# A masked two-scale 3x3 convolution: one more band by four products, and wider VectorE operations

## What was changed

Band 2, of four row pairs, becomes fast as well. The differences are taken over bands 2 and 3 in one piece and for both kinds: one operation for the inner ones, one for the outer ones. In a plane the odd rows come first, the mask is applied by one operation per kind instead of two, and the difference for M3 has its sign turned, so that both output rows use the same scale. A pair of output rows is one block again; the differences stand before and after the rows of band 1 instead of between them. TensorE waits for both rows of the band two before at once, and for the inner and outer differences apart.

```diff
-    ODD = (H // 2 + 1) * PITCH + 4
-    PLANE = 2 * ODD
+    EVEN = (H // 2 + 1) * PITCH + 4
+    PLANE = 2 * EVEN
...
-    FAST = (3,)
+    FAST = (2, 3)
+    FAST_AT = BAND[FAST[0]][0]
+    FAST_PAIRS = PAIRS - FAST_AT
+    FAST_SUMS = FAST_PAIRS * PITCH + 2
...
                 if fast(n, band):
                     if early(n):
                         pe.wait_ge(s_wT["l"], 3)
-                    pe.wait_ge(s_diff["l"], 2 * fast_index(n, band) + 2)
+                        pe.wait_ge(s_wT["h"], 3)
                     products("l", p, band, "M1")
+                    pe.wait_ge(s_inner, n)
                     products("l", p, band, "M2").then_inc(s_low_inner, 1)
-                    pe.wait_ge(s_out, 2 * g - 3)
+                    pe.wait_ge(s_outer, n)
+                    pe.wait_ge(s_out, 2 * g - 2)
                     products("l", p, band, "M0")
-                    pe.wait_ge(s_out, 2 * g - 2)
                     products("l", p, band, "M3").then_inc(s_low, 1)
...
-                for y, at in ((0, ODD), (1, PITCH)):
-                    nc.vector.tensor_tensor(
-                        rows(plane[k][p][:, :], at + a0 * POOL // 2 * PITCH + 2, PITCH, (a1 - a0) * POOL // 2
-                             ).rearrange("p (a y) w -> p a y w", y=POOL // 2),
...
+                flat = plane[k][p]
+                to = bass.AP(flat.tensor, flat.offset + a0 * POOL // 2 * PITCH + 2,
+                             [list(flat.ap[0]), [PITCH, (a1 - a0) * POOL // 2], [EVEN + PITCH, 2], [1, W]])
+                nc.vector.tensor_tensor(
+                    to, clipped[k][:, elements(q)].rearrange("p (r s w) -> p r s w", s=2, w=W),
+                    mask[k][p][:, a0:a1, :].unsqueeze(2).to_broadcast([P, a1 - a0, POOL, W]),
+                    ALU.mult).then_inc(s_plane[k], 1)
...
+            def inner_differences(n, p):
+                at = FAST_AT * PITCH
+                for k in "lh":
+                    dve.wait_ge(s_plane[k], prepared(n))
+                nc.vector.tensor_tensor(inner[p][:, :, :], planes[p][:, :, at:at + FAST_SUMS],
+                                        planes[p][:, :, EVEN + PITCH + at:EVEN + PITCH + at + FAST_SUMS],
+                                        ALU.subtract).then_inc(s_inner, 1)
+
+            def outer_differences(n, p):
+                at = FAST_AT * PITCH
+                for k in "lh":
+                    dve.wait_ge(s_plane[k], prepared(n))
+                def pick(first, second):
+                    both = planes[p][:, :, :]
+                    return bass.AP(both.tensor, both.offset + at + first,
+                                   [list(both.ap[0]), list(both.ap[1]), [second - first, 2], [1, FAST_SUMS]])
+                nc.vector.tensor_tensor(outer[p][:, :, :, :], pick(PITCH, EVEN), pick(0, EVEN + PITCH), ALU.subtract
+                                        ).then_inc(s_outer, 1)
...
+            def out_rows(n, p, band):
                 g = BANDS * n + band
-                f = fast_index(n, band)
+                common = [shared[band % 2][:, 0:columns(band)] for _ in range(2)]
                 dve.wait_ge(s_shared, g + 1)
...
+                if fast(n, band):
+                    f = fast_index(n, band)
+                    dve.wait_ge(s_high, TILES * g + 2)
+                    for e, scale in enumerate((neg_out_scale, out_scale["h"])):
+                        nc.vector.scalar_tensor_tensor(middle[band][:, e, :], tile(band, "M2"), scale[:, 0:1],
+                                                       common[e], ALU.mult, ALU.add).then_inc(s_middle, 1)
+                    common = [middle[band][:, e, :] for e in range(2)]
+                for e in range(2):
                     dve.wait_ge(s_high, TILES * g + 2 + e)
+                    if fast(n, band):
+                        dve.wait_ge(s_middle, 2 * f + 1 + e)
+                    nc.vector.scalar_tensor_tensor(y_rows(p, band, e), by_rows(tile(band, "AB"[e])),
+                                                   out_scale["h"][:, 0:1], by_rows(common[e]), ALU.mult, ALU.add
                                                    ).then_inc(s_out, 1)
...
                 out_rows(n, p, 0)
                 if ahead > 0:
                     row_sums("h", m, mp)
-                out_row(n, p, 1, 0)
+                    inner_differences(m, mp)
+                out_rows(n, p, 1)
                 if ahead > 0:
-                    differences("l", m, mp, 3)
-                out_row(n, p, 1, 1)
-                if ahead > 0:
-                    differences("h", m, mp, 3)
+                    outer_differences(m, mp)
```

More of the change, by code:

```diff
@@ L78, in conv_program @@
         clipped = {k: sb(f"clipped_{k}", [P, HW], F16) for k in "hl"}
[L79 to L83, removed]
+        planes = [sb(f"planes{p}", [P, 2, PLANE], F16) for p in range(2)]
+        plane = {k: [planes[p][:, j, :] for p in range(2)] for j, k in enumerate("lh")}
+        rowsums = [sb(f"rowsums{p}", [P, 2, SUMS], F16) for p in range(2)]
+        rowsum = {k: [rowsums[p][:, j, :] for p in range(2)] for j, k in enumerate("lh")}
+        outer = [sb(f"outer{p}", [P, 2, 2, FAST_SUMS], F16) for p in range(2)]
+        inner = [sb(f"inner{p}", [P, 2, FAST_SUMS], F16) for p in range(2)]
         halves = [sb(f"halves{p}", [P, BY, POOL // 2 * W], F32) for p in range(2)]
@@ L88, in conv_program @@
         shared = [sb(f"shared{s}", [P, N_MAX], F32) for s in range(2)]
-        upper = sb("upper", [P, N_MAX], F32)
-        lower = sb("lower", [P, N_MAX], F32)
+        middle = {b: sb(f"middle{b}", [P, 2, BAND[b][1] * W], F32) for b in FAST}
         outer_taps = {k: sb(f"outer_taps_{k}", [P, 3, C], F16) for k in "hl"}
@@ L95, in conv_program @@
         wraw = {k: sb(f"wraw_{k}", [P, TAPS, C], F32) for k in "hl"}
-        wint = {k: sb(f"wint_{k}", [P, TAPS, C], I16) for k in "hl"}
+        wint = sb("wint", [P, TAPS, C], I16)
         wq = {k: sb(f"wq_{k}", [P, MATS, C], F16) for k in "hl"}
@@ L143, in conv_program @@
         s_plane = {k: sem(f"plane_ready_{k}") for k in "hl"}
-        s_diff = {k: sem(f"differences_ready_{k}") for k in "hl"}
-        s_upper = sem("upper_ready")
-        s_lower = sem("lower_ready")
+        s_outer = sem("outer_differences_ready")
+        s_inner = sem("inner_differences_ready")
+        s_middle = sem("middle_sums_ready")
         s_neg = sem("neg_out_scale_ready")
@@ L166, in conv_program @@
         PRODUCTS = {"T": ((None, 3),), "A": ((0, 0), (2, G21)), "B": ((1, G01), (3, 6)),
-                    "M1": ((None, GP),), "M2": (("d1-d2", GM),), "M0": (("d0-d2", 0),), "M3": (("d1-d3", 6),)}
+                    "M1": ((None, GP),), "M2": (("d1-d2", GM),), "M0": (("d0-d2", 0),), "M3": (("d3-d1", 6),)}
         def moving(k, p, band, row, dx):
             t0, count = BAND[band]
+            j = "lh".index(k)
             if row == "d1-d2":
-                return rows(inner[k][band][p][:, :], 1 + dx, PITCH, count)
-            if row in ("d0-d2", "d1-d3"):
-                return rows(outer[k][band][p][:, int(row == "d1-d3"), :], 1 + dx, PITCH, count)
+                return rows(inner[p][:, j, :], (t0 - FAST_AT) * PITCH + 1 + dx, PITCH, count)
+            if row in ("d0-d2", "d3-d1"):
+                return rows(outer[p][:, j, int(row == "d0-d2"), :], (t0 - FAST_AT) * PITCH + 1 + dx, PITCH, count)
             if row is None:
-                return rows(rowsum[k][p][:, :], t0 * PITCH + 1 + dx, PITCH, count)
-            return rows(plane[k][p][:, :], row % 2 * ODD + (t0 + row // 2) * PITCH + 1 + dx, PITCH, count)
+                return rows(rowsum[k][p], t0 * PITCH + 1 + dx, PITCH, count)
+            return rows(plane[k][p], (1 - row % 2) * EVEN + (t0 + row // 2) * PITCH + 1 + dx, PITCH, count)
         def columns(band):
@@ L288, in borders @@
                 for k in "lh":
-                    flat = plane[k][p][:, :]
+                    flat = plane[k][p]
                     last = H // 2 * PITCH
[L291 to L294, removed]
+                    sides = bass.AP(flat.tensor, flat.offset + PITCH,
+                                    [list(flat.ap[0]), [EVEN + PITCH, 2], [PITCH, H // 2 - 1], [1, 2]])
+                    for part in (flat[:, 0:2], sides, flat[:, last:EVEN + PITCH + 2],
+                                 flat[:, EVEN + last + PITCH:PLANE]):
                         shape = list(part.shape)
@@ L387, in low @@
                     if new:
-                        pe.wait_ge(s_out, 2 * g - 3)
+                        pe.wait_ge(s_out, 2 * g - 2)
                     products("l", p, band, "A")
-                    if new:
-                        pe.wait_ge(s_out, 2 * g - 2)
                     products("l", p, band, "B").then_inc(s_low, 1)
@@ L397, in high @@
                 if fast(n, band):
-                    if early(n):
-                        pe.wait_ge(s_wT["h"], 3)
-                    pe.wait_ge(s_diff["h"], 2 * fast_index(n, band) + 2)
```

(30 more changed lines are left out.)

## The program it belongs to

```python
pooled = x.reshape(B, C, H // 8, 8, W // 8, 8).mean(axis=(3, 5))
mask = repeat(repeat(pooled >= 0.05, 8, axis=2), 8, axis=3)
x_high = where(mask, x, 1e-5)
x_low = where(mask, 1e-5, x)
y = conv3x3(quant_uint(x_high, scale_high, 8 bits), quant_per_channel(w_high, 8 bits)) \
  + conv3x3(quant_uint(x_low, scale_low, 4 bits), quant_per_channel(w_low, 4 bits))
```

## The kernel as it stood

| what | value |
|---|---|
| median of three runs | 654.63 us |
| lowest and highest | 653.79 and 655.41 us |
| the profiled execution's own time | 652.52 us |
| span of the profile | 650.8 us |
| PE (TensorE matmul) busy | 625.9 us, 96% |
| DVE (VectorE) busy | 545.5 us, 84% |
| ACT (ScalarE) busy | 483.8 us, 74% |
| DMA moved | 152.25 MB, 234 GB/s |

### One profiled run, no edit

How to read it: one execution, slowest core, us unless ns; L and a number is a source line. 1 busy time by engine, 2 the same in 40 slices (tenths; PEclk the granted TensorE clock), 3 DMA queues, 4 the chain that set the end, 5 groups by cost and what they waited for, 6 DMA issues and landing times.

```text
span 650.8 us, 11025 instructions
## 1 busy us (share of the span) xinstructions
PE 625.9 (96%) x3714; PEld 360.6 (55%) x3714; DVE 545.5 (84%) x805; ACT 483.8 (74%) x491; POOL 83.9 (13%) x90
## 2 busy tenths in 40 slices
PE   3779999999999999999999999999999999999996
PEld 1345555555555555555555555555555555555554
DVE  7979988889988888988888898888898888889833
ACT  6669877787787777787778778777777877877542
POOL 3411011111011011011101101101101110100000
PEclk9889999999999999999999999999999999999999
DMA  6488998888987988887888888898888888871122
GB/s 270 149 255 251 287 286 223 249 249 251 281 272 265 283 220 222 260 247 259 284 248 225 236 243 262 269 289 222 220 257 239 269 278 255 225 219 63 79 99 100
DMA packets 48010, 152.25 MB, mean 234 GB/s; under 512 B 2688, under 2 KB 30048, under 8 KB 44032
## 3 DMA queue, kind: packets, MB, share of 16 engines
q1 hardware_dynamic: 14400, 103.95, 41.4%
q0 software_dynamic: 33600, 48.17, 35.9%
HBM read 100.73 MB, written 51.38 MB: 234 GB/s over the span
## 4 chain that ended last, share of the span: by engine, by line
PE 95%; ACT 2%; DVE 1%; DMA 1%; issue 0%; DVEq 0%; SPq 0%
PE psum L357 95%; DMA wraw_l<-w_low 1%; ACT rounded_h L471 0%; ACT psum L506 0%; ACT wT_l L488 0%; DVE pooled L645 0%; PE psum L343 0%; DVE w_max_l L599 0%; ACT wT_h L488 0%; DVE ybuf L737 0%; DVEq L63 0%; DVE wq_l L622 0%; DVE wint_l L606 0%; DVE upper L721 0%; DVE wq_l L611 0%
## 5 line engine op out<-in xcount | busy, mean ns | idle before, releaser
L506 ACT ACTIVATE psum<-psum,ratio 128x1344 f32<-128x1344 f32 (+2 forms) x159 | 174.4, 1097 | 123.9 <-PE psum L357 122.9
L357 PE MATMUL psum<-plane_l,wT_l 128*128 128x448 f16 (+1 forms) x1164 | 207.6, 328 | 0.0
L357 PE MATMUL psum<-plane_h,wT_h 128*128 128x448 f16 (+1 forms) x1164 | 205.3, 326 | 0.0
L737 DVE SCALAR_TENSOR_TENSOR ybuf<-psum,out_scale_h,shared 128x448 f32<-128x448 f32 (+1 forms) x194 | 111.3, 602 | 64.6 <-PE psum L357 54.3
L357 PEld LDWEIGHTS psum<-plane_l,wT_l 128*128 128x128 f16 x1164 | 114.3, 98 | 77.7 <-issue 2.7
L357 PEld LDWEIGHTS psum<-plane_h,wT_h 128*128 128x128 f16 x1164 | 113.4, 98 | 76.5 <-issue 1.4
L471 ACT ACTIVATE rounded_l<-xbuf,inv_act_l 128x1568 int16<-128x1568 f32 (+1 forms) x64 | 101.7, 1591 | 4.6 <-DMA xbuf<-x 4.6
L527 ACT ACTIVATE shared<-psum,bias,out_scale_h 128x448 f32<-128x448 f32 (+1 forms) x128 | 86.3, 674 | 23.2 <-PE psum L357 22.6
L471 ACT ACTIVATE rounded_h<-xbuf,inv_act_h 128x1568 int16<-128x1568 f32 (+1 forms) x64 | 101.9, 1594 | 0.0
L357 PE MATMUL psum<-rowsum_l,wT_l 128*128 128x448 f16 (+1 forms) x384 | 87.1, 336 | 2.3 <-ACT wT_l L488 2.3
L357 PE MATMUL psum<-rowsum_h,wT_h 128*128 128x448 f16 (+1 forms) x384 | 86.6, 334 | 2.6 <-ACT psum L506 2.5
(11 more groups left out here) (79 smaller groups left out, 413.5 us busy)
## 6 DMA issues: line engine op xcount, KB each, us to landing
xbuf<-x SPq DMA_DIRECT2D x31, 1568.0 KB, 7.1
halves<-x POOLq DMA_DIRECT2D x60, 784.0 KB, 8.2
y<-ybuf SPq DMA_DIRECT2D x32, 896.0 KB, 3.6
y<-ybuf SPq DMA_DIRECT2D x32, 672.0 KB, 4.5
xbuf<-x SPq DMA_DIRECT2D x1, 896.0 KB, 7.8
xbuf<-x SPq DMA_DIRECT2D x1, 672.0 KB, 5.1
wraw_l<-w_low SPq DMA_DIRECT2D x1, 576.0 KB, 3.8
wraw_h<-w_high SPq DMA_DIRECT2D x1, 576.0 KB, 6.1
```

The lines of the kernel that those rows point to most:

```text
L357: last = nc.tensor.matmul(out, wT[k][:, mat, :], moving(k, p, band, row, dx), start=(k == "l" and j == 0), stop=(j == len(parts) - 1), ski ...
L506: return nc.scalar.activation(banks, banks, ACT.Identity, scale=ratio[:, 0:1])
L737: nc.vector.scalar_tensor_tensor(y_rows(p, band, e), by_rows(tile(band, "AB"[e])), out_scale["h"][:, 0:1], by_rows(shared[band % 2][:, 0:c ...
```

## Forecast, written ahead of the run

The prediction took TensorE to bound the steady state: 654.6 us less 18.3 us for removed products plus 0.7 us for waits in the first images gave 637.0 us, 8 times in 10 between 635.0 and 641.0 us.

## Measured

New time over old: 0.976, so faster.

The changed kernel takes 639.05 us (median of four runs, 637.60 to 640.48) against 655.02 us for the kernel before (653.79 to 655.54): the ratio is 0.976, with a 95% interval of 0.973 to 0.979, and the gain 16.0 us. The profiled execution of the changed kernel took 637.60 us, with a span of 635.8 us.

What follows compares the result with a forecast made beforehand.

Steps and rivals of the forecast that it cites:

- that of the first images: First images, where VectorE is late: up to 1 us of new waits allowed, 0.7 us in the sum.
- The main cause: Band 2 on TensorE: six products fewer at 0.098 us, 0.59 us an image, 18.3 us over 31 images.
- VectorE fits in: Steady image: VectorE's work grows to about 18.0 us, under the 18.62 us image, with about 0.9 us idle.
- What the change adds: VectorE, each image: band 2 adds 0.75 us, differences some 0.6 us, merged masks give back about 0.15 us.
- the 16.8 us taken for the old work: VectorE's work an image before the change, from 2.43 us idle in the 19.21 us image.
- One reading by position: Rows of band 1 end about 0.3 us later in the image, over 1 us ahead of the product needing their banks.
- the merged masks: Mask operations on VectorE: merging them gives back about 0.15 us an image.
- an operation that loses its rate: Outer difference on VectorE at twice 0.51 ns an element: 19.4 us an image, kernel about 661 us; slower given 0.07.

Runs made afterwards that it cites:

- the second trace: The changed kernel run again without any edit, on the chip of the band 2 plain run: 637.21 us, ratio 0.976 to the kernel before.

## Looking back

### Why the prediction was right, and where it was off

The forecast was 637.0 us, 635.0 to 641.0; measured were 639.05 us against 655.02 us, a gain of 16.0 us where 17.6 us had been expected. Size and mechanism of the gain in a steady image held; one term of the sum, that of the first images, was too small. Images are counted from 0, and all but the first have the changed band.

**The main cause.** TensorE sets the time of an image, and the change takes six products of 224 columns off it (three of 15 for each kind, in band 2), 0.59 us in each of 31 images. The distance of the starts, 0.098 us a product, was the right measure. (The mean duration of such a product in the rows is 265 ns, because neighbours overlap; by that the gain would have come out at 49 us.) The image went from 19.21 to 18.62 us, as forecast. With band 2 plain again and all else of the change kept, the kernel took 653.58 us, beside 652.84 us for the kernel before and 637.21 us for the changed one on that chip, with the image back at 19.21 us.

**VectorE fits in.** The forecast gave VectorE about 18.0 us of work an image and 0.9 us of idle time; measured were 17.7 us and 0.93 us. The step held, with the work 0.3 us overestimated. What the change adds came as forecast, by the distances of the starts: 0.73 us for two operations on band 2, 0.59 us for the differences and 0.14 us back from the masks, 1.18 us against 1.20 us. So the 0.3 us lies in the 16.8 us taken for the old work, which had only VectorE's two long idle times taken off. One reading by position came out the other way, without harm: the rows of band 1 were to end 0.3 us later in the image, and they end 0.3 us earlier (12.50 us behind TensorE's first product of the image instead of 12.79 us), since one difference of 0.79 us stands ahead of them now, where two stood between them that took 0.86 us, and the merged masks save 0.14 us. They end 1.45 us ahead of the product that needs their banks, as forecast. How much hangs on VectorE was shown by computing the outer difference a second time: with 1.52 us more, VectorE bounded the image at 19.14 us. The kernel took 656.98 us, with 19.5 us of span over the changed kernel: 15.6 us are the longer images, which by themselves spend nearly all of the gain, and 3.9 us were lost in image 1, where the late pooled data stopped TensorE for 3.48 us and the granted clock was 0.51 for 5.9 us behind the stop.

**The rival, an operation that loses its rate,** did not come about. The outer difference, which has one stride more than before, takes 1,602 ns for 2,792 elements and the inner one 879 ns for 1,396, 0.52 ns an element, the rate of before.

**The merged operations.** The forecast let the merged masks give back 0.15 us of VectorE's time and put none of it into the sum. With the masks and differences split again and band 2 fast, the kernel took 638.58 us, a ratio to the kernel before of 0.978 (0.975 to 0.981) against 0.976 (0.973 to 0.979); VectorE's idle time fell only from 0.93 to 0.72 us. The merging is margin and not gain.

**The term that was mis-sized** is that of the first images: "up to 1 us of new waits", with 0.7 us in the sum. Image 1 alone lost 2.7 us in one trace of the changed kernel and 2.3 us in the other. VectorE waited in image 0 for the data to pool for image 2, until 44.49 us instead of 41.54 us, and then gave image 1 its output rows too late; TensorE stood at three waits. Of the 2.95 us, 1.47 us are a transfer issued later and 1.48 us a longer flight, with the load of image 3 issued 2.8 us behind it instead of 3.9 us. With that load held back until the data was there (and the store behind it with it), the flight was at least 4.5 us shorter, VectorE did not wait, image 1 lost 0.7 us, and the kernel took 635.47 us, a ratio of 0.972 (0.969 to 0.974). That interval meets the changed kernel's, 0.976 (0.973 to 0.979), at its edge; the reading rests on image 1 within the traces. So about 2.0 us of the loss (1.6 us beside the second trace) came with the late landing, which the forecast had not looked at. Why the transfer was issued later and the load nearer to it than in the one trace of the kernel before was not isolated.

The other 0.7 us, as much as the forecast had in its sum, hang on VectorE's work ahead of the rows of band 1 in image 1. With the operations split the data was in time as well, VectorE took 0.41 us longer for this stretch, and image 1 lost 1.1 us instead of 0.7 us. An estimate from the traces says why the kernel before lost nothing there. Before, the second row of band 1 ended at 63.92 us and the product that waits for it started at 64.54 us, 0.62 us of slack. With the load held back VectorE's stretch is 0.32 us longer (17.42 instead of 17.10 us), the shorter band 2 brings TensorE there 0.29 us sooner, and since TensorE now waits for both rows at once, it needs the second row three products, or 0.58 us, sooner: 1.19 us in all, which leaves 0.57 us of waiting against the 0.55 us measured. The joined wait is half of that, and the forecast gave it no cost; the kernel with the two waits apart was not run. Image 1 also began 0.4 us later than before the change; its cause was not isolated.

That an old wait grew into a loss has the same root as the gain. Before, a landing at 41.54 us cost TensorE nothing, and with band 2 plain one at 43.05 us did not either. In the changed kernel TensorE needs the rows of band 1 earlier and VectorE has less idle time, so what was slack is now on the path.

### What to carry to other kernels

Price a removed matmul by the distance of starts in the timeline, not by its mean duration, and then add up the engine that comes next: here VectorE had 0.93 us of an 18.62 us image left, and 1.5 us more took it back to 19.14 us, next to the old 19.21 us. When operations are merged on an engine that does not bound, expect margin and no time. Look at the fill of the pipeline apart from the steady state: an idle gap that ends with a transfer is a time that can move, and in a tighter schedule it may reach the engine that bounds.

### What the runs showed of the hardware

**Two transfers at once.** The second pooled-data transfer of 784 KB (a strided read that adds to what is there, through GpSimd's queue) flew 10.7 us with a head start of 3.9 us over a 1,568 KB load from another queue, 15.8 us with a head start of 1.5 us, and at most 7.7 us with the load and the 896 KB store behind it held back. The Trainium skill, page "DMA: Bandwidth & Descriptors", section "Queues, rings and completion order", says that each DMA engine serves in turn the queue rows that have work, packet by packet; the flights agree with a sharing of that kind. In the steady state the flights grew as well: the page's median for a store of 896 KB went from 3.6 us before to 7.1 us after, and was 3.6 us again with band 2 plain. The 2% less time for the same bytes is not the reason: with the outer difference computed twice an image took 19.14 us, and the median stayed at 7.3 us. What is was not isolated. GpSimd, which issues the pooled-data transfers, waited longer for them (347 us against 278 us over the kernel); no computing engine waited for a transfer between 100 and 590 us.

**TensorE's clock at the start.** The executions began image 1 up to 4 us apart; part of that lies in the granted clock, which no edit was meant to touch. In one stretch, from 19 to 29 us, the granted clock was 1.00 with pooling moved later, and 0.83 in the changed kernel (rows: core, us, busy times and counts, clock, DMA share, GB/s):

```profile
19.00:29.00 10.00, 6.38 (x41) 3.14 (x39) 9.76 (x11) 8.23 (x11) 3.85 (x6) 1.00 0.63 214
```

```profile
19.00:29.00 10.00, 7.71 (x59) 4.16 (x57) 8.78 (x10) 7.75 (x10) 2.97 (x6) 0.83 0.64 219
```

In the second, the first products of kind h started 0.36 us apart, the lower of the clock's two levels (1.2 GHz), and the later ones 0.19 us, at 2.4 GHz; in the first all were at 0.19 us. With the operations split the clock was 0.66 in this stretch and image 1 began at 52.2 us, with pooling later at 48.2 us. TensorE had idled 1.0 us just before these products of kind h in all three. A longer stop cost the clock in one trace: with the outer difference computed twice TensorE stood idle for 3.48 us, and the granted clock was 0.51 in the next 5.9 us, with products 0.37 us apart, and 1.00 behind them. An earlier start is not an earlier end: with pooling later, the load of image 3 was issued 2.2 us earlier, nearer behind the pooled data's transfer, and the time came out the same. Such differences are as large as those that the first images were asked about, and so each trace was read within itself, image 1 against a steady image.
